# Blocks 4 to 7 of x read turned over and normalised on VectorE and ScalarE, their sums taken during the first group's keys

## What was changed

FIRST, the first block that takes the turned way, goes from 8 to 4. Blocks 4 to 7 are loaded turned into xt; their transposes and ScalarE's copies are gone, and two small matmuls a block come in. For blocks 4, 5 and 6 these stand at new places: (group, tile, matmul) in MEAN_EARLY and VAR_EARLY, that is in key tiles 9, 11, 13 and 15 of group 0 and value tiles 0 and 2 of group 1; block 7 uses the general places. The load of block 5 is issued after the first key tile instead of before the fifth, that of block 6 before the sixth instead of the last. From tile 8 on three PSUM banks are used in place of four, since bank 3 holds the mean and variance.

```diff
--- before.py
+++ after.py
@@ -30,11 +30,13 @@
 KB = 1024
 LEAD = 2
 
-FIRST = 8
+FIRST = 4
 
 
 MEAN_AT = {(3, 0): 3, (6, 16): 4, (9, 28): 5, (12, 16): 6}
 VAR_AT = {(4, 28): 3, (8, 8): 4, (11, 28): 5, (14, 16): 6}
+MEAN_EARLY = {(0, 9, 16): 4, (0, 13, 8): 5, (1, 0, 16): 6}
+VAR_EARLY = {(0, 11, 8): 4, (0, 15, 0): 5, (1, 2, 8): 6}
 
 
 
@@ -301,11 +303,11 @@
 
 
 def kv_bank(e):
-    return e % 4 if e < 16 else e % 3
+    return e % 4 if e < 8 else (e + 1) % 3
 
 
 def kv_free(e):
-    return e - 3 if e < 16 else e - 2
+    return e - 3 if e < 11 else e - 2
 
 
 def build():
@@ -535,46 +537,39 @@
             turn(4 * b + q, xn[xin_of(b)][:, q // 2, 1024 * (q % 2):1024 * (q % 2 + 1)])
 
         def spread(g, tile, i):
-            b = 4 * g + MEAN_AT.get((tile, i), -NBLK)
+            b = MEAN_EARLY.get((g, tile, i), 4 * g + MEAN_AT.get((tile, i), -NBLK) if g else -1)
             if FIRST <= b < NK:
                 t.wait_ge(s_sx, b - FIRST + 1)
-                if b > FIRST:
+                if b == FIRST:
+                    t.wait_ge(s_ev, 8)
+                else:
                     t.wait_ge(s_rb, b - FIRST)
                 t.matmul(mean_at, frac, sxa, start=True, stop=True, skip_group_check=True).then_inc(s_mn, 1)
-            b = 4 * g + VAR_AT.get((tile, i), -NBLK)
+            b = VAR_EARLY.get((g, tile, i), 4 * g + VAR_AT.get((tile, i), -NBLK) if g else -1)
             if FIRST <= b < NK:
                 t.wait_ge(s_sqs, b - FIRST + 1)
                 t.matmul(var_at, frac, sqs[:, 0, :], start=True, stop=True, skip_group_check=True).then_inc(s_vr, 1)
 
-        def value_part(b, h, turning):
+        def value_part(b, h):
             e = ev_v(b, h)
-            if b < FIRST:
-                t.wait_ge(s_te, 4 * (b + 1))
-            else:
-                t.wait_ge(s_nh, 2 * (b - FIRST) + 1)
-            if e >= 4:
-                t.wait_ge(s_ev, kv_free(e))
+            t.wait_ge(s_nh, 2 * (b - FIRST) + 1)
+            t.wait_ge(s_ev, kv_free(e))
             for i in range(IC):
-                if b >= FIRST and h == 0 and i == 16:
+                if h == 0 and i == 16:
                     t.wait_ge(s_nh, 2 * (b - FIRST) + 2)
-                if turning is not None and i % 8 == 0:
-                    turn_x(turning, i // 8)
                 spread(b // 4, e % 16, i)
                 mm = t.matmul(pp[:, kv_bank(e), :], xnt[:, R.xslot(b), i, :], wv[:, h, i, :],
                               start=(i == 0), stop=(i == IC - 1))
             mm.then_inc(s_acc, 1)
 
-        def key_part(g, h, turning):
+        def key_part(g, h):
             e = ev_k(g, h)
             s0 = R.slot0(g)
             t.wait_ge(s_ev, kv_free(e))
             if g == 0:
                 t.wait_ge(s_wk[h], 16)
             for i in range(IC):
-                if turning is not None and i % 8 == 0:
-                    turn_x(turning, i // 8)
-                if g >= 1:
-                    spread(g, e % 16, i)
+                spread(g, e % 16, i)
                 mm = t.matmul(pp[:, kv_bank(e), :], wk[:, h, i, :], xnt[:, s0:s0 + 4, i, :],
                               start=(i == 0), stop=(i == IC - 1))
             mm.then_inc(s_acc, 1)
@@ -621,10 +616,10 @@
             else:
                 for k in range(4):
                     b = 4 * g + k
-                    value_part(b, 0, b + 1 if k < 3 and b + 1 < FIRST else None)
-                    value_part(b, 1, None)
+                    value_part(b, 0)
+                    value_part(b, 1)
             for h in range(KVH):
-                key_part(g, h, 4 if g == 0 and h == 4 else None)
+                key_part(g, h)
 
         def query_matmul(x):
             k, i = x // IC, x % IC
@@ -992,14 +987,13 @@
                     evict_kv(ev_v(k, 0))
                 for k in range(4):
                     evict_kv(ev_v(k, 1))
-                rstd(4)
             else:
                 for k in range(4):
                     b = 4 * g + k
-                    if k < 3 and b + 1 < FIRST:
-                        copy_turned(b + 1)
-                        if b + 2 < FIRST:
-                            rstd(b + 2)
+                    if b == 4:
+                        squares(6)
+                    if b == 5:
+                        rstd_spread(6)
                     evict_kv(ev_v(b, 0))
                     if k == 1:
                         squares(4 * g + 3)
@@ -1009,9 +1003,14 @@
                     if k == 2:
                         squares(4 * g + 4)
             for h in range(KVH):
-                if g == 0 and h == 4:
-                    copy_turned(4)
-                    rstd(5)
+                if g == 0 and h == 1:
+                    squares(4)
+                if g == 0 and h == 3:
+                    rstd_spread(4)
+                if g == 0 and h == 5:
+                    squares(5)
+                if g == 0 and h == 7:
+                    rstd_spread(5)
                 if g >= 1 and h == 0:
                     rstd_spread(4 * g + 4)
                 evict_kv(ev_k(g, h))
@@ -1223,7 +1222,8 @@
                 return
             g, k = b // 4, b % 4
             v.wait_ge(s_rb, b - FIRST + 1)
-            v.wait_ge(s_acc, 16 * (g if k else g - 1))
+            if b > 4:
+                v.wait_ge(s_acc, 16 * (g if k else g - 1))
             stored = R.stored_before(b)
             if stored:
                 v.wait_ge(s_own[R.xslot(b)], 16 * stored)
@@ -1236,15 +1236,26 @@
             par = xin_of(b)
             for c in range(8):
                 if c % 4 == 0:
-                    v.wait_ge(s_x[par][c // 4], 16 if b < 4 else 16 * (b // 2))
+                    v.wait_ge(s_x[par][c // 4], 16)
                 st = v.bn_stats(stx[:, 6 * c:6 * c + 6], xin[par][:, 512 * c:512 * (c + 1)])
             st.then_inc(s_bst, 1)
             aggr(b, stx)
             normalise(b, xn[par], xin[par].rearrange("p (h c) -> p h c", h=2), s_nm)
+        sums(4)
+        centre(4)
+        normed(4)
+        sums(5)
+        centre(5)
+        sums(6)
         for g in range(1, NK // 4):
             normed(4 * g + 1)
-            normed(4 * g + 2)
-            sums(4 * g + 3)
+            if g == 1:
+                centre(6)
+                sums(7)
+                normed(6)
+            else:
+                normed(4 * g + 2)
+                sums(4 * g + 3)
             centre(4 * g + 3)
             normed(4 * g + 3)
             sums(4 * g + 4)
@@ -1726,12 +1737,7 @@
         def load_x(b):
             if b >= NK:
                 return
-            if 6 <= b < FIRST + 2:
-                sy.wait_ge(s_tr, 4 * (b - 1))
             for h in range(2):
-                if b < FIRST:
-                    load_x_half(sy, b, h)
-                    continue
                 if b >= FIRST + 2:
                     sy.wait_ge(s_nh, 2 * (b - 2 - FIRST) + h + 1)
                 sy.dma_start(xt[b % 2][:, 16 * h:16 * h + 16, :],
@@ -1783,12 +1789,13 @@
                     if k == 2:
                         load_x(b + 3)
             for h in range(KVH):
-                if g == 0 and h == 4:
-                    store_own(4)
+                if g == 0 and h == 1:
                     sy.wait_ge(s_vst0, 8 * 16)
                     load_x(5)
+                if g == 0 and h == 5:
+                    load_x(6)
                 if g == 0 and h == 7:
-                    load_x(6)
+                    store_own(4)
                 if 0 < g < NG - 1 and h == 1:
                     store_own(4 * g + 4)
                     load_x(4 * g + 6)
```

## The computation

```python
x = L0_attn_q                                  # (2, 4096, 4096) f32
x = x + _layernorm(_L0_attn_ref(_layernorm(x), w_qkv, w_dense))
x = x + _layernorm(_L0_ffn_ref(_layernorm(x), w12, b12, w3, b3))

def _layernorm(x, eps=1e-5):                   # over the 4096 features
    return (x - mean(x)) / sqrt(var(x) + eps)
def _L0_attn_ref(q, w_qkv, w_dense):           # 32 heads, 8 key/value heads of 128, causal
    qs, ks, vs = split(q @ w_qkv.T)
    ...
    return softmax(causal(scale * qs @ ks.T)) @ vs @ w_dense.T
def _L0_ffn_ref(x, w12, b12, w3, b3):
    x1, x2 = split(x @ w12.T + b12)
    return (silu(x1) * x2) @ w3.T + b3
```

## Where the time went without the edit

| | |
|---|---|
| time, median of 3 runs | 3444.18 us (3442.39 to 3677.15) |
| profiled execution | 3446.81 us, span of its slowest core (core 7) 3445.3 us |
| spans of cores 0 to 7 | 3424.5, 3379.2, 3416.1, 3441.9, 3421.9, 3384.6, 3420.8, 3445.3 us |
| TensorE busy | 3347.9 us, 97% |
| VectorE, ScalarE busy | 1864.3 us (54%), 1151.2 us (33%) |
| chain that ended last | TensorE 91% of the span |
| DMA share from 100 to 140 us (by 10 us) | 1.00, 1.01, 1.02, 1.03 |
| DMA share from 140 to 160 us | 0.62, 0.38 |

### Its profile

The page is one execution under the profiler, slowest core; times in us unless marked ns, Lnnn a source line. Parts: engine busy times, 40 slices in busy tenths (PEclk is TensorE's granted clock), DMA queues, the critical chain, the costliest instruction groups (busy, mean ns, idle before and its releaser), DMA issues.

```text
span 3445.3 us, 47338 instructions; the slowest of 8 cores (3379.2 to 3445.3 us)
## 1 busy us (share of the span) xinstructions
PE 3347.9 (97%) x16928; PEld 1641.0 (48%) x16928; DVE 1864.3 (54%) x1735; ACT 1151.2 (33%) x1347; POOL 357.7 (10%) x508
## 2 busy tenths in 40 slices
PE   6999999999999999999999899999999999999997
PEld 3444444444444444444444344475555555544454
DVE  3256667666148888888889410175444444412126
ACT  2122222222157788788778300132000000000004
POOL 1000000000001112112112301010000001100000
PEclk9999999999999999999999999999999999999998
DMA  9832222323532232232220735576666656785447
GB/s 217 187 129 92 93 91 106 104 81 128 165 65 47 52 62 50 47 58 57 48 53 10 134 73 103 98 138 136 113 112 112 110 109 109 134 206 104 78 91 236
DMA packets 148694, 356.73 MB, mean 104 GB/s; under 512 B 49760, under 2 KB 87520, under 8 KB 132576
## 3 DMA queue, kind: packets, MB, share of 16 engines
q0 software_dynamic: 48384, 191.91, 31.6%
q1 hardware_dynamic: 100064, 161.61, 14.5%
HBM read 491.88 MB, written 53.48 MB: 158 GB/s over the span
## 4 chain that ended last, share of the span: by engine, by line
PE 91%; DVE 3%; DMA 3%; ACT 1%; issue 1%; POOL 1%; SPq 0%; DVEq 0%; ACTq 0%; POOLq 0%
PE pp L824 18%; PE pp L578 13%; PE pp L563 11%; PE pp L727 11%; PE pp L644 11%; PE pp L877 9%; PE pp L671 3%; PE pp L690 3%; PE pp L673 3%; PE pp L692 3%; PE pp L590 2%; DVE acc L1322 2%; PE pp L815 1%; DMA yout<-oqr 1%; DMA xres<-xb 1%
## 5 line engine op out<-in xcount | busy, mean ns | idle before, releaser
L1060 ACT ACTIVATE pex<-pp,bsb 128x1024 bf16<-128x1024 f32 (+1 forms) x632 | 679.9, 1085 | 157.2 <-PE pp L673 134.2
L1322 DVE TENSOR_TENSOR acc<-acc,pex 128x1024 f32<-128x1024 f32 x488 | 616.6, 1263 | 80.1 <-ACT pex L1060 44.0
L644 PE MATMUL pp<-xto,wq 128*128 128x384 bf16 (+1 forms) x2048 | 487.7, 352 | 9.2 <-ACT q L1035 8.4
L578 PE MATMUL pp<-xnt,wk 128*128 128x512 bf16 x2048 | 448.9, 379 | 0.0
L877 PE MATMUL pp<-ring,x4g 128*128 128x512 bf16 (+1 forms) x2016 | 389.6, 357 | 5.9 <-DMA x4g<-X4DR 5.9
L727 PE MATMUL pp<-ring,attn 128*128 128x512 bf16 (+1 forms) x2016 | 392.8, 356 | 1.0 <-ACT ytm L1079 1.0
L563 PE MATMUL pp<-wv,xnt 128*128 128x512 bf16 x1792 | 392.6, 379 | 0.0
L578 PEld LDWEIGHTS pp<-xnt,wk 128*128 128x128 bf16 x2048 | 200.3, 98 | 234.0
L644 PEld LDWEIGHTS pp<-xto,wq 128*128 128x128 bf16 x2048 | 197.2, 98 | 239.7 <-issue 30.7
L877 PEld LDWEIGHTS pp<-ring,x4g 128*128 128x128 bf16 x2016 | 197.7, 98 | 197.9 <-issue 8.7
L727 PEld LDWEIGHTS pp<-ring,attn 128*128 128x128 bf16 x2016 | 196.8, 98 | 187.8 <-issue 3.8
(11 more groups left out here) (113 smaller groups left out, 2991.4 us busy)
## 6 DMA issues: line engine op xcount, KB each, us to landing
raw<-wgd POOLq DMA_DIRECT2D x120, 512.0 KB, 7.1
xt<-xbt SPq DMA_DIRECT2D x48, 1024.0 KB, 7.5
wq<-wqd POOLq DMA_DIRECT2D x32, 1024.0 KB, 7.9
ring<-wdd POOLq DMA_DIRECT2D x64, 512.0 KB, 5.6
ring<-w3d POOLq DMA_DIRECT2D x64, 512.0 KB, 7.3
xs<-xb SPq DMA_DIRECT2D x16, 1024.0 KB, 11.8
wv<-wvd POOLq DMA_DIRECT2D x16, 512.0 KB, 31.5
wk<-wkd POOLq DMA_DIRECT2D x8, 1024.0 KB, 58.1
```

What stands on the lines that cost most here:

```text
L578: mm = t.matmul(pp[:, kv_bank(e), :], wk[:, h, i, :], xnt[:, s0:s0 + 4, i, :], start=(i == 0), stop=(i == IC - 1))
L644: mm = t.matmul(pp[:, bank, 0:128 * w], wq[:, h, i, :], xto[:, lo:lo + w, 128 * i:128 * (i + 1)], start=(i == 0), stop=(i == IC - 1))
L1060: s.activation(M.pex[:, n % R.npex, 0:w], src[:, 0:w], AF.Exp, bias=bsb[:, SHIFT_COL:SHIFT_COL + 1]).then_inc(s_exp, 1)
L1322: v.tensor_tensor(both, both, ex.rearrange("p (a c) -> p a c", a=2), ALU.add).then_inc(s_add, 1)
```

## Measured

Change in run time: +0.42%.

The changed kernel took 3458.55 us (median of 7 runs) beside 3444.63 us for the kernel before on the same chip: a ratio of 1.0042, 95% interval 1.0031 to 1.0054. It is 0.4% slower. In its profiled execution (3458.4 us) the slowest core is core 3 with 3456.3 us, where it had 3441.9 us before.

A forecast was written before the change was run, and what follows sets the result against it. TensorE was taken to bound the kernel where the change acts; +19 us of waits less 5 us saved gave +14 to 15 us, so 3459 us, 0.4% slower, range 3446 to 3470.

The forecast's parts named there:

- the main cause: Key tiles of group 0: the small matmuls stand in TensorE's order and make it wait for late blocks; +19 us in all.
- The saving: TensorE: 16 transpose groups (7.0 us) go, small matmuls (some 1.8 us) come; 5.2 us saved, 0.15%.
- Block 4's wait: Tile 9, matmul 16: mean wanted at 117.0 us, ready at about 132, so TensorE stands for 15 us.
- the way to 3439 us: Strongest other side: block 4's turned load lands some 11 us sooner, no wait left; no separate chance given.
- Block 5's wait: Block 5 lands near 152 us as before; its mean at 158 is just met, otherwise a few us more.
- Variances of blocks 6 and 7: Group 1: both share VectorE, centring of block 7 after block 6 is scaled; waits of 1 and 3 us.
- Nothing later takes it up: After the waits: the +14 to 15 us stays to the end, as TensorE is 91% of the chain that ended last.

## Afterwards

### Why the prediction was right

The forecast was 3459 us and the time is 3458.55 us; the main cause was named rightly, three of its terms were mis-sized and one was missing, and they offset each other. That the total came within 1 us is therefore partly luck.

**The main cause.** The change puts small matmuls that need blocks 4 and 5 of x into TensorE's unbroken row of key matmuls, earlier than those blocks can be there. The blocks come no later than before (block 4 on core 3 at 120.9 us against 120.5; block 5's load is issued on core 7 at 145.6 us against 145.8). TensorE stands for 12.25 and 5.74 us on core 7 (12.04 and 4.17 us on core 3). In the changed kernel with half of the key weights' load left out, and with three of the four loads that remain issued only behind block 4's, TensorE waited for neither sum on these two cores, and the time was 0.9987 (0.9976 to 0.9998) of the kernel before. With half the load left out but block 4 still crowded, block 5's wait was gone, block 4's was 7.24 us on core 7, and the ratio was 1.0013. The kernel before with half the load gained nothing (1.0002, 0.9992 to 1.0013), so the lighter load by itself makes no kernel faster.

**The saving: as forecast.** Sixteen groups of transposes at 0.44 us, 7.0 us, less eight small matmuls at about 0.22 us, 1.8 us. In the run just told, without a wait for a sum, the stretch from the first to the last key matmul (the stage) took 845.3 us on core 3 against 846.5 us in the kernel before with the same half left out, and it still held 2.2 us of waits for variances and 1.5 us for weights: 845.3 - 2.2 - 1.5 is 4.9 us under 846.5, where 5.2 were forecast.

**Block 4's wait: right, a little large.** 15 us were forecast from a landing at 128.15 us and a first key tile at 106.6. On core 7 of the changed kernel the block was there at 122.15 and that tile began at 103.25, and the wait was 12.25 us. Both of the forecast's numbers came from core 7 alone, which was late in that execution. VectorE on core 3, first the kernel before, then the changed one:

```profile
120.53 2.47 DVE L1240 BATCH_NORM_STATS2 stx<-xs 128x6 f32<-128x512 f32 x4 [7.23 <-DMA xs<-xb]
```

```profile
120.88 1.23 DVE L1196 TENSOR_TENSOR pp<-xt 128x1024 f32<-128x1024 f32 x1 [8.00 <-DMA xt<-xbt]
```

The forecast's own sum with core 3's numbers (there at 120.53, first key tile at 102.47) gives 11.2 us, an estimate, and core 3 waited 12.04. These rows also answer the way to 3439 us that the forecast named, a turned load of block 4 that lands 11 us sooner: on core 3 it is there 0.35 us later than the load it replaces, on core 7 6.0 us sooner, and a long wait is left on both.

**Block 5's wait: mis-sized.** The forecast had block 5 there near 152 us and TensorE at its mean's place at 158, so that the sum was "just met", with a few us more if not, and put nothing on it in the total. On core 7 the block was there at 155.9 and the small matmul could start at 159.8, but TensorE stood waiting from 154, as its row of matmuls had begun 3.3 us sooner and block 4 had held it 2.7 us less, of which the lower clock (below) took 1.2 us back: 5.74 us. The two waits don't simply add. Even without a wait for block 4, TensorE can't pass block 5's mean before the first values are stored, block 5 is loaded and its sum taken. The chain of core 7 has these links: 41.38 us for a store of 128 KB, 9.82 us for the load, 3.6 us for the sum.

**Variances of blocks 6 and 7: right in kind.** 1 and 3 us were forecast, 0.44 and 1.76 us measured, and they stayed at 2.2 us together in the runs with half of the key weights left out and in those with the loads in another order, so they come from VectorE's order of work and not from late loads.

**Missing: the lower clock behind a wait.** Windows of core 3 of the changed kernel, where TensorE stood from 112.7 to 124.8 us (busy times, granted clock, DMA share, GB/s):

```profile
113.00:117.00 4.00, 0.00 (x0) 0.00 (x0) 0.00 (x0) 0.00 (x0) 0.00 (x0) 0.99 1.02 217
117.00:120.00 3.00, 0.00 (x0) 0.00 (x0) 0.00 (x0) 0.00 (x0) 0.00 (x0) 0.50 1.02 192
...
127.00:130.00 3.00, 3.00 (x8) 1.06 (x7) 3.00 (x2) 1.88 (x1) 0.00 (x0) 0.50 1.01 170
130.00:134.00 4.00, 4.00 (x19) 1.82 (x18) 2.34 (x2) 1.56 (x1) 0.00 (x0) 0.93 1.02 167
```

The granted clock is 0.50, the lower of its two levels (1.2 of 2.4 GHz), while the engine stands, and still when it works again: 8 matmuls in 3.00 us, where 0.217 us each is usual. The 56 matmuls behind the wait took 14.84 us on core 3 and 13.44 on core 7 instead of 12.25; behind the second wait 13.42 and 13.62. Together 3.8 us on core 3, 2.6 on core 7. The forecast put nothing on this. The Trainium skill, TensorE: Matmul & The Clock Gate, sections "What's actually happening" and "Wait — 56ns, not 53.3ns?", has the same two levels and 426.7 ns between matmuls of 512 columns at the lower one, 215.7 ns at the upper; the trace agrees with the upper (0.217 us) and with 8 in 3.00 us comes near the lower.

**The sum, core 7.** Waits 12.25 + 5.74 + 0.44 + 1.76 = 20.2; lower clock 2.6; small matmuls 1.8 and, as those behind a wait took 0.56 instead of 0.22 us, 0.8 more; transposes -7.0. That is +18.4 us, and the stage grew from 846.8 us (106.6 to 953.4) to 865.1 us (103.3 to 968.4), by 18.3. The forecast's +14 to 15 holds for the end of the stage, 953.4 to 968.4, only because the first key tile began 3.3 us sooner in this execution. No run shows that the change moves that tile: in one execution of the kernel before it began at 102.5 us on core 3 and at 106.6 on core 7.

**The sum, core 3.** Here the kernel before had waits of its own for normalised x, 0.56 and 2.00 us, and time at the lower clock behind the second. Three rows of TensorE:

```profile
178.00 0.61 PE L529 MATMUL pp<-cst,xn 128*128 128x128 bf16 x8 [2.00 <-DVE xn L1185]
178.44 3.37 PE L563 MATMUL pp<-wv,xnt 128*128 128x512 bf16 x8
181.61 0.85 PE L529 MATMUL pp<-cst,xn 128*128 128x128 bf16 x8
```

From 179 to 182 us the granted clock is 0.50. Eight matmuls take 3.37 us there instead of 1.89, and the next group of transposes 0.85 instead of 0.61: 1.7 us more, and 4.3 us with the waits. All of this goes with the transposes. So on core 3: waits 12.04 + 4.17 + 0.44 + 1.76 = 18.4, lower clock 3.8, small matmuls 1.8 + 0.8, transposes -7.0, the old waits and their clock -4.3: +13.5 us, and the stage grew from 851.0 us (102.5 to 953.5) to 864.6 us (102.2 to 966.8), by 13.6. What the forecast lacked (4.2 us for block 5, 3.8 us for the clock) is nearly made up by what it had too high (3 us for block 4, 1.8 us for the variances) and by the 4.3 us that it did not know of.

**Nothing later takes it up: right.** On core 3 the stage ended 13.3 us later (953.5 to 966.8) and the core 14.4 us later (3441.9 to 3456.3). On core 7 the stage ended 15.0 us later and the core only 6.3 us in the two profiled executions (3445.3 to 3451.6), but in the other executions of the changed kernel core 7 took 3454.9 to 3457.9 us, so that is scatter and no recovery that can be counted on.

**What was ruled out.** Three PSUM banks instead of four cost 6 us when put into the kernel before alone (ratio 1.0021), since ScalarE there waits 21.5 us for late block 4 ahead of three evictions. In the changed kernel ScalarE evicts first, and no wait of TensorE for an eviction is seen in that stretch. Nor is one seen in the changed kernel with half of the key weights left out and no wait for a sum, where no such wait could hide it. That the three banks cost nothing inside the change is read from these traces; the change with four banks was not run.

**What stays open.** By how much the whole change would gain with all weights loaded and no wait for a sum was not measured. Issuing the last four heads' weights after block 4 gave 1.0018 (8.66 us of block 4's wait left on core 3, none of block 5's); issuing the last seven after it gave 1.0046 (none of block 4's, 22.15 us of block 5's).

### What to carry to other kernels

A small operation put into a busy engine's order is a deadline for all that feeds it: before moving work off the bound engine, compare the place where its result is now wanted with the landing time that the old trace shows, on more than one core; here 117 us against 128 us was worth more than the 5.2 us saved. Follow the buffer as well as the data: block 5 could not land sooner because a store had to leave its buffer, and the store was slow behind a third party's loads. Moving one load ahead in a full DMA can just move the wait, so see who stands behind it: with seven heads' weights put behind block 4, its wait went from 12.0 us to 0 and block 5's from 4.2 to 22.2 us, while with four put behind it both fell, to 8.7 us and 0.

### What was new of the hardware

- A store of 128 KB took 41.4 us to land (40.8 us in the kernel before) while the DMA engines were nearly full and most of it was weights. From 60 to 150 us on core 3, q0, the weights' queue, had 2156 packets and 81.3% of the engines; q1, which has the store, had 1757 packets and 17.3%, so that a packet of q0 took 3.8 times as long. With half of the key weights left out none of these stores took over 27.4 us on core 7. The Trainium skill, DMA: Bandwidth & Descriptors, section "Queues, rings and completion order", says that each DMA engine takes turns between the queues with work by whole packets. The two shares fit that where one queue's packets take longer; no run here measures the turns themselves.
- A wait of 12 us costs more than 12 us: 1.2 to 2.6 us at the lower clock came on top, and after waits of 4.2 and 5.7 us still 1.2 and 1.4 us. A wait of 2.00 us in the kernel before was followed by the lower level too (granted clock 0.50 from 179 to 182 us, 1.7 us more). Behind waits of 0.44 and 1.76 us no such stretch is seen (52 matmuls in 11.39 us, as elsewhere).
- The new rule for PSUM banks (three in place of four) cost 6 us in the kernel before and showed no wait in the changed one, by the order in which ScalarE stood.
